# Three residual tiles kept on chip through the attention, thirteen moved through five row buffers

**Profile.** The page is one execution under the profiler, slowest core; times in us unless marked ns, Lnnn a source line. Parts: engine busy times, 40 slices in busy tenths (PEclk is TensorE's granted clock), DMA queues, the critical chain, the costliest instruction groups (busy, mean ns, idle before and its releaser), DMA issues.

```text
span 1536.6 us, 33032 instructions; the slowest of 8 cores (1501.4 to 1536.6 us)
## 1 busy us (share of the span) xinstructions
PE 1324.7 (86%) x13320; PEld 804.8 (52%) x13320; DVE 494.3 (32%) x1059; ACT 541.6 (35%) x672; POOL 335.5 (22%) x386
## 2 busy tenths in 40 slices
PE   3999888999997988767888557999989979999996
PEld 1545423444444444334445335767767756767674
DVE  4820476871234443425543530111111101111110
ACT  1842523221135878666777411111111101111111
POOL 3330100344001111110100112323232312232321
PEclk9999989999999999787889868999999989999998
DMA  9999999999999999999996483563463694297473
GB/s 200 216 121 110 128 110 110 185 190 118 136 156 111 123 150 142 154 142 148 155 142 111 161 296 106 135 189 55 105 211 59 156 314 113 43 280 211 107 226 64
DMA packets 66452, 229.98 MB, mean 150 GB/s; under 512 B 12992, under 2 KB 14016, under 8 KB 63872
## 3 DMA queue, kind: packets, MB, share of 16 engines
q0 software_dynamic: 53776, 172.55, 67.8%
q1 hardware_dynamic: 12240, 46.93, 9.9%
q10 hardware_dynamic: 288, 8.39, 1.4%
HBM read 520.39 MB, written 109.31 MB: 410 GB/s over the span
## 4 chain that ended last, share of the span: by engine, by line
PE 61%; DMA 24%; DVE 5%; issue 5%; ACT 3%; POOL 0%; SPq 0%; DVEq 0%; POOLq 0%; ACTq 0%
PE PO L791 15%; PE PSQ L773 12%; DMA out<-A 10%; DMA accT<-wb,N 8%; PE PSQ L457 7%; PE PSQ L566 4%; PE PSQ L609 3%; PE PO L631 3%; PE PSQ L545 3%; DMA N<-wb,N 3%; PE PO L661 2%; PE PSQ L513 2%; PE PSQ L562 2%; PE PSQ L574 2%; PE PSQ L570 2%
## 5 line engine op out<-in xcount | busy, mean ns | idle before, releaser
L1350 ACT ACTIVATE N<-PSQ 128x1024 bf16<-128x1024 f32 x272 | 267.1, 1022 | 74.0 <-PE PSQ L609 37.5
L1371 ACT ACTIVATE N<-PSQ 128x512 bf16<-128x512 f32 x156 | 93.2, 597 | 532.7 <-PE PSQ L773 532.7
L773 PE MATMUL PSQ<-A,accT 128*128 128x128 bf16 x2688 | 159.1, 223 | 17.3 <-DMA accT<-wb,N 16.4
L773 PEld LDWEIGHTS PSQ<-A,accT 128*128 128x128 bf16 x2688 | 157.2, 100 | 22.7 <-issue 18.5
L791 PE MATMUL PO<-accT,N 128*128 128x512 bf16 x672 | 153.5, 388 | 15.1 <-DMA accT<-wb,N 15.1
L631 PE MATMUL PO<-accT,N 128*128 128x66 bf16 x2176 | 124.0, 201 | 27.9 <-issue 19.8
L1247 DVE TENSOR_SCALAR N<-PO,N 128x512 f32<-128x512 f32 x78 | 55.0, 747 | 286.6 <-PE PO L791 286.6
L1600 POOL DMA_INDIRECT out<-N x39 | 63.0, 1616 | 357.6 <-DVE N L1247 336.0
L791 PE MATMUL PO<-N 128*128 128x512 bf16 x576 | 131.2, 387 | 9.9 <-DMA N<-wb,N 9.9
L609 PE MATMUL PSQ<-N 64*128 64x256 bf16 (+1 forms) x1392 | 114.8, 263 | 25.5 <-ACT N L1350 15.8
L773 PEld LDWEIGHTS PSQ<-A,N 128*128 128x128 bf16 x2304 | 130.1, 98 | 4.2
(11 more groups left out here) (245 smaller groups left out, 1503.8 us busy)
## 6 DMA issues: line engine op xcount, KB each, us to landing
wb<-w POOLq DMA_DIRECT2D x16, 4096.0 KB, 91.0
accT<-x SPq DMA_DIRECT2D x16, 512.0 KB, 11.1
out<-accT SPq DMA_DIRECT2D x16, 512.0 KB, 16.6
A<-out SPq DMA_DIRECT2D x16, 512.0 KB, 13.9
out<-A SPq DMA_DIRECT2D x16, 512.0 KB, 19.2
accT<-wb ACTq DMA_DIRECT2D x1, 4096.0 KB, 13.1
accT<-wb SPq DMA_DIRECT2D x2, 2048.0 KB, 11.8
N<-wb SPq DMA_DIRECT2D x1, 4096.0 KB, 25.5
```

The lines of the kernel that those rows point to most:

```text
L773: ins = pe.matmul(out=QB[n][:, m * 128:(m + 1) * 128], lhsT=W1R[s][:, u:u + 128], rhs=xT[i % 2][:, kc * 128:(kc + 1) * 128], start=(m == 0 ...
L1350: a.activation(out=PT[n % NP], in_=PSQ[:, (n % 2) * 1024:(n % 2) * 1024 + 1024], func=AF.Exp, scale=0.125).then_inc(sm["a_exp"], 1)
L1371: a.activation(out=hidT[i % 2][:, n * 512:(n + 1) * 512], in_=QB[n], func=AF.Silu).then_inc(sm["a_silu"], 1)
```

**Old kernel.**

| what | value |
|---|---|
| time, median of 3 runs (range) | 1547.31 us (1545.67 to 1547.83) |
| profiled execution: its own time | 1538.21 us |
| its span on the slowest core (core 2) | 1536.6 us |
| spans of the 8 cores | 1501.4 to 1536.6 us |
| busy share of TensorE, ScalarE, VectorE, GpSimd | 86%, 35%, 32%, 22% |
| row tiles: first store, out<-accT | x16, 512.0 KB, 16.6 us to landing |
| row tiles: load, A<-out | x16, 512.0 KB, 13.9 us to landing |
| row tiles: second store, out<-A | x16, 512.0 KB, 19.2 us to landing |
| weight casts, wb<-w | x16, 4096.0 KB, 91.0 us to landing |

**Computes.**

```python
x = x + linear_attention(layernorm(x))         # elu+1 features, 16 heads
x0 = x
h = layernorm(x0)
h = h + mla(rmsnorm(h, g1))                    # 16 heads, latent of 512, causal softmax
h = h + moe(rmsnorm(h, g2))                    # top 2 of 8 experts, hidden size 2048
out = x0 + h
```

**Modification.** Tiles 9, 10 and 11 (`KEEP`) are not stored to `out` and loaded back: they stay in `accT`, in the part between `vOn` and `Wo2`, and are read and updated there. The other thirteen (`MOVED`) go through five row buffers instead of four; the fifth lies in N3, where the ring of attention outputs `OB` shrinks from 8 tiles to 6 (`NO`). A store of a row tile no longer has to land before the next row tile's store can be issued: at tile `qt` the queue waits for the store of tile `qt-2` and loads the tile that takes its buffer.

```diff
+KEEP = (9, 10, 11)
+MOVED = [t for t in range(16) if t not in KEEP]
+RB = 5
...
-    NP, NO = 4, 8
+    NP, NO = 4, 6
...
+    rowbuf = [A4f[:, 0, :], A4f[:, 1, :], A4f[:, 3, :], A4f[:, 2, :], N3[:, 6144:8192].bitcast(F32)]
...
+    def row(t):
+
+        return acc(t) if t in KEEP else rowbuf[MOVED.index(t) % RB]
...
         def rows_begin(qt):
-            v.wait_ge(sm["dYr%d" % (qt % 4)], 16 * (qt // 4 + 1))
+            if qt not in KEEP:
+                i = MOVED.index(qt)
+                v.wait_ge(sm["dYr%d" % (i % RB)], 16 * (i // RB + 1))
...
-            v.tensor_scalar(out=XS[qt % 2], in0=A4f[:, qt % 4, :], scalar1=mv2[:, 2 * qt:2 * qt + 1],
+            v.tensor_scalar(out=XS[qt % 2], in0=row(qt), scalar1=mv2[:, 2 * qt:2 * qt + 1],
...
-            g.tensor_add(out=A4f[:, qt % 4, :], in0=A4f[:, qt % 4, :], in1=XS[qt % 2]).then_inc(sm["g_res"], 1)
+            g.tensor_add(out=row(qt), in0=row(qt), in1=XS[qt % 2]).then_inc(sm["g_res"], 1)
...
-        for t in range(NT):
+        for t in MOVED:
             y.wait_ge(sm["v_res"], 2 * t + 2)
             y.dma_start(out=out[t * 128:(t + 1) * 128, :], in_=acc(t)).then_inc(sm["dYs"], 16)
-        y.wait_ge(sm["dYs"], 16 * NT)
-
-        def y_rows(qt):
-            if qt >= 4:
-                y.wait_ge(sm["dOut%d" % (qt % 4)], 16 * (qt // 4))
-            y.dma_start(out=A4f[:, qt % 4, :], in_=out[qt * 128:(qt + 1) * 128, :]).then_inc(sm["dYr%d" % (qt % 4)], 16)
+        y.wait_ge(sm["dYs"], 16 * len(MOVED))
+
+        def y_rows(i):
+            if i >= RB:
+                y.wait_ge(sm["dOut%d" % (i % RB)], 16 * (i // RB))
+            t = MOVED[i]
+            y.dma_start(out=row(t), in_=out[t * 128:(t + 1) * 128, :]).then_inc(sm["dYr%d" % (i % RB)], 16)
 
         y.wait_ge(sm["t_pj"], 48)
-        for qt in range(4):
-            y_rows(qt)
+        for i in range(RB - 1):
+            y_rows(i)
+        y.wait_ge(sm["t_pj"], len(PJ))
+        y_rows(RB - 1)
         for qt in range(NT):
-            if 1 <= qt <= NT - 4:
-                y_rows(qt + 3)
+            if qt - 2 in MOVED and MOVED.index(qt - 2) + RB < len(MOVED):
+                y_rows(MOVED.index(qt - 2) + RB)
             y.wait_ge(sm["v_z"], qt + 1)
             y.dma_start(out=zd[qt * 128:(qt + 1) * 128, :], in_=zb[qt % 3]).then_inc(sm["dZ%d" % (qt % 3)], 16)
             y.wait_ge(sm["g_res"], qt + 1)
-            y.dma_start(out=out[qt * 128:(qt + 1) * 128, :], in_=A4f[:, qt % 4, :]).then_inc(sm["dOut%d" % (qt % 4)], 16)
+            y.dma_start(out=out[qt * 128:(qt + 1) * 128, :], in_=row(qt)).then_inc(
+                sm["dOutK" if qt in KEEP else "dOut%d" % (MOVED.index(qt) % RB)], 16)
         y.wait_ge(sm["t_yl"], 2)
+        y.wait_ge(sm["dOutK"], 16 * len(KEEP))
```

More of the change, by code:

```diff
@@ L37 @@
     "dWk", "dWv", "dWq", "dG1", "dG2", "dWdkv", "dWo", "dWq2", "dWuk", "dWuv", "dWo2", "dPad",
-    "dCast0", "dCast1", "dCast2", "dCast3", "dCast4", "dCast5", "dCast6", "dCast7", "dYs", "dYr0", "dYr1", "dYr2", "dYr3", "dOut0", "dOut1", "dOut2", "dOut3", "dZ0", "dZ1", "dZ2", "dZg0", "dZg1", "dZg2", "dZg3", "dZg4", "dZg5",
+    "dCast0", "dCast1", "dCast2", "dCast3", "dCast4", "dCast5", "dCast6", "dCast7", "dYs", "dYr0", "dYr1", "dYr2", "dYr3", "dYr4", "dOut0", "dOut1", "dOut2", "dOut3", "dOut4", "dOutK", "dZ0", "dZ1", "dZ2", "dZg0", "dZg1", "dZg2", "dZg3", "dZg4", "dZg5",
     "dFirst1", "dFirst2", "dFirst3", "dFirst4", "dW1A", "dW1B", "dW2A", "dW2B", "dY",
@@ L933, in vector_program @@
             if kind == "v":
-                v.wait_ge(sm["dYs"], 16 * NT)
+                v.wait_ge(sm["dYs"], 16 * len(MOVED))
                 v.wait_ge(sm["a_norm"], NT)
@@ L1236, in tokens_out @@
             v.tensor_copy(out=xT[i % 2], in_=XB[i % 2]).then_inc(sm["v_xt"], 1)
-        v.wait_ge(sm["dOut3"], 16 * 4)
+        v.wait_ge(sm["dOut2"], 16 * 3)
         tokens_out(0)
@@ L1319, in scalar_program @@
             if kind == "v":
-                a.wait_ge(sm["dYs"], 16 * NT)
+                a.wait_ge(sm["dYs"], 16 * len(MOVED))
                 a.wait_ge(sm["a_norm"], NT)
@@ L1483, in gpsimd_program @@
         g.dma_start(out=Wuv, in_=wd["fWuv"].rearrange("(k p) n -> p k n", p=128)).then_inc(sm["dWuv"], 16)
-        g.wait_ge(sm["dYs"], 16 * NT)
+        g.wait_ge(sm["dYs"], 16 * len(MOVED))
         g.wait_ge(sm["a_norm"], NT)
@@ L1581, in gpsimd_program @@
         g.wait_ge(sm["dZ2"], 16 * 5)
-        for q in range(3):
-            g.wait_ge(sm["dOut%d" % q], 16 * 4)
+        g.wait_ge(sm["dOut0"], 16 * 3)
+        g.wait_ge(sm["dOut1"], 16 * 3)
+        g.wait_ge(sm["dOut3"], 16 * 2)
+        g.wait_ge(sm["dOut4"], 16 * 2)
+        g.wait_ge(sm["dOutK"], 16 * len(KEEP))
         g.wait_ge(sm["dPad"], 32)
@@ L1598, in gpsimd_program @@
             else:
-                g.wait_ge(sm["dOut3"], 16 * 4)
+                g.wait_ge(sm["dOut2"], 16 * 3)
             g.indirect_dma_start(out=out, out_offset=Row(ap=tokI[:, BLOCK[i]:BLOCK[i] + 1], axis=0), in_=ysc[i % YB],
```

**Outcome.** Faster: a run takes 1.4% less time than it did.

| | before | after |
|---|---|---|
| time, median of 4 runs each (range) | 1546.49 us (1543.75 to 1547.83) | 1524.61 us (1521.68 to 1527.29) |
| ratio of the times, 95% interval | | 0.986 (0.9837 to 0.9884) |
| profiled execution: its own time, its span | 1538.21 us, 1536.6 us | 1524.86 us, 1523.2 us |
| softmax attention, first exponential to last, mean of the 8 cores (range) | 378.5 us (374.5 to 382.9) | 358.3 us (355.5 to 360.6) |
| last exponential to first expert matmul, mean | 41.9 us | 41.2 us |

A forecast was written before the change was run, and what follows sets the result against it. TensorE and ScalarE were taken to pace the softmax attention, both stopped by VectorE's waits for row tiles. Of 28 to 29 us at stake 25 were counted, the experts' part only shifting: 1547.3 - 25 = 1522 us, range 1509 to 1537 us.

The forecast's parts named there:

- All six waits go: Softmax attention: VectorE's six waits for row tiles, tiles 6 to 11, 57.4 us in all, were all expected gone.
- loads of tiles 5 to 8 would be issued some 20 us earlier: Sync engine's queue in the attention: these loads wait for the store two tiles back, so each is issued some 20 us earlier.
- the margin that was argued for it: Row loads in the attention: issue some 20 us earlier was held to be more than the longest wait, 11.9 us.
- Tiles 9 to 11 need no load: Softmax attention: tiles 9 to 11 need no load, so their waits, among the six, were expected gone.
- 25 us forecast: Softmax attention: gain counted as 25 us, below the 28 to 29 us at stake, as the reference stretch may hold caught-up work.
- 28 to 29 us were at stake: Four attention stretches with the waits: at the next stretch's pace their work takes 131 or 132 us instead of 160.
- The clock: TensorE's clock in the attention, 0.77 where the stall is worst and 0.89 behind it, was claimed already in the sum.
- The other side: Experts' start: first weights come no sooner, stores in flight and shorter ring cost 4 us, ending at 1551 us; slower: chance 0.04.

**Why the prediction was right, and where its sum was off.**

**The main cause.** The kernel became 21.9 us faster (1546.49 to 1524.61 us) because VectorE no longer waits for row tiles in the softmax attention. Before, these waits were 52.6 us on the mean of the cores, and the attention took 378.5 us; now there are none, and it takes 358.3 us, 20.2 us less. The waits came from a chain in the sync engine's queue: each load and each store was issued only when the last store had landed (257.4 us of waits on core 2, now 12.4 us). That it is this and not the smaller traffic is shown by runs: with all sixteen tiles moved as before, but five buffers and two stores in flight, the ratio was 0.9897 and, compared again, 0.986, against 0.986 and 0.9887 for the whole change. The mean span of the eight cores fell by 18.7 us with all tiles moved and by 21.0 us with the whole change.

**"All six waits go": right.** No core has one left. It was forecast that loads of tiles 5 to 8 would be issued some 20 us earlier; on core 2 it was 19, 31, 38 and 38 us. One store freed of the other shortens the chain by a step for every tile, so the lead adds up. That was needed. The forecast looked only at when a load is issued, and a load that now stands behind a store in the queue landed 25.9 us after its issue and not 13.8 us (medians). By these numbers a lead of 20 us at issue is some 8 us at landing (an estimate), less than the waits for tiles 6 and 7 on core 2, 8.6 and 11.2 us. With the leads of 31 and 38 us the load of tile 6 landed at 577.8 us, 8.0 us before VectorE read it, and that of tile 7 at 598.4 us, 10.1 us before. So the outcome was as forecast, but by this estimate the margin that was argued for it would not have been enough. With the queue's order changed alone, and four buffers, 37.1 us of waits stayed.

**"Tiles 9 to 11 need no load": true, but not needed.** Without kept tiles their loads are also in time. Keeping them alone took the waits for these three away and gave a ratio of 0.9936; beside the other two parts it adds nothing that these runs resolve. So the parts overlap: alone they took 9.9 us (order), 15.6 us (kept tiles) and 16.7 us (fifth buffer) off the mean span, 42.2 us if they added up, and together 21.0 us.

**The size: 25 us forecast, 21.9 us measured.** The mechanism was right and the term of the sum was a little too large. It came from one core: by the pace of the stretch behind the waits, 28 to 29 us were at stake on core 2, cut to 25 us. Core 2 did lose 27.4 us of attention in this pair of profiles (382.9 to 355.5 us), and its pace came out as taken, 32.05 us of ScalarE's work in 40 us against 32.3. But core 2 had the largest waits of the eight, 57.4 us against a mean of 52.6, and the time is that of the slowest core of each run. A single core also scatters: among the four profiles without any such wait its attention takes from 355.5 to 368.6 us. Over the timed runs core 2's whole span fell by 20.6 us (1537.1 to 1516.5 us), no more than that of the mean core. Cores 3 and 7, which ended last after the change in the profile, lost only 20.4 and 16.7 us. The mean over the cores, 20.2 us, is the better base.

**Why 52.6 us of waits are worth 20 us.** TensorE runs on for some time when VectorE stops. The trace of before shows it around one wait, of 11.87 us, on core 2 (start us, us, engine, line, operation; in brackets the idle time before it and what ended it). VectorE:

```profile
679.07 0.31 DVE L1052 TENSOR_SCALAR hotV<-N 128x128 bf16<-128x128 bf16 x1
691.25 0.81 DVE L1092 TENSOR_SCALAR stg<-A,mv,rs 128x1024 f32<-128x1024 f32 x1 [11.87 <-DMA A<-out]
```

TensorE in the same stretch:

```profile
684.95 0.39 PE L609 MATMUL PSQ<-N 64*128 64x256 bf16 x4
685.27 0.42 PE L631 MATMUL PO<-accT,N 128*128 128x66 bf16 x8
685.53 0.38 PE L661 MATMUL PO<-accT,stg 128*128 128x512 bf16 x1
694.11 0.36 PE L673 MATMUL PO<-gwb,WSb 128*128 128x8 bf16 x8 [8.20 <-DVE scrF L1117]
694.40 0.61 PE L609 MATMUL PSQ<-N 64*128 64x256 bf16 x4
...
698.49 0.39 PE L609 MATMUL PSQ<-N 64*128 64x256 bf16 x4
```

VectorE stops at 679.4 us and TensorE at 685.9 us, 6.5 us later; then it stands 8.20 us, as VectorE goes on at 691.25 us and needs 2.9 us more until TensorE's next input is there. So of this wait of 11.87 us all but 3.7 us reach TensorE, and many short waits are cheap. Counting only the part of each wait above 4 us gives 28.4 us before, 12.7 with the order alone, 6.1 with kept tiles alone and 3.2 with the fifth buffer alone (means of the cores). Against the kernel before, this part fell by 15.7, 22.3 and 25.2 us, and by 28.4 us with order and fifth buffer together; the mean span fell by 9.9, 15.6, 16.7 and 18.7 us, 0.63 to 0.70 us for each us. By the full waits the same price would be 0.64, 0.43, 0.38 and 0.36 us, so they do not fit as well. The 4 us are chosen for the fit; the 3.7 us of the one wait above agree with them, and no other wait was taken apart so.

**The clock.** After its 8.20 us of idle, TensorE needs 0.61 us for a group of four matmuls that took 0.39 us before and takes 0.39 us again from 698.5 us on. Three stretches of the same core say why (length; busy PE, PEld, DVE, ACT, POOL, with counts; granted clock as a share of full speed; DMA share; GB/s):

```profile
685.90:694.10 8.20, 0.01 (x1) 0.02 (x1) 2.64 (x9) 0.59 (x1) 0.00 (x0) 0.64 0.99 128
694.10:698.40 4.30, 4.29 (x49) 3.07 (x49) 3.63 (x22) 3.07 (x5) 1.53 (x3) 0.50 1.05 178
698.50:704.00 5.50, 4.99 (x88) 3.06 (x87) 5.19 (x12) 5.01 (x6) 1.43 (x1) 1.00 1.06 148
```

The clock fell while TensorE idled; behind the wait it is at 0.50, the lower of its two levels (1.2 GHz), and from 698.5 us at 1.00 (2.4 GHz). The granted clock from 560 to 720 us was 0.86 before and is 0.94 on this core. The Trainium skill (TensorE: Matmul & The Clock Gate, "HAM oscillation — how this bites in real kernels") describes this: a wait for data lets the clock gate throttle, and the work behind it starts cold. This trace agrees. The forecast took its pace from the measured stretches, which hold the lower clock already, and rightly did not add it.

**The other side did not come.** The danger named was that the experts' first weights would not come sooner. The time from the last exponential to the first expert matmul stayed at 41 us (41.9 and 41.2), so the start of the experts moved forward with the attention. The smaller output ring, six tiles instead of eight, shows no new wait of VectorE: in front of the line that writes to the ring (1090) it idles 0.5 us in all on core 2, as before in front of the same line (1082); the kernel with only the fifth buffer, which has that ring too, was faster, not slower. The shorter ring was not tried alone, without the fifth buffer.

**What to carry to other kernels.**

When a ring of buffers is refilled by one queue, look at what each issue waits for: a load that stands behind the landing of the last store runs at the pace of landings (20 to 28 us a tile here), however many bytes there are. One more buffer, or a wait for the store before the last, breaks it; here the wait for the store before the last gave 0.6% alone and the buffer 0.9%, of 1.4% for the whole change, and the traffic saved by keeping tiles on chip gave nothing that these runs resolve beside them. Look at landing times again after the order of a queue is changed: a load moved behind a store took 25.9 us and not 13.8 us. Price a wait of a helper engine by where the main engine stops, not by its length, and take it from all cores and several runs: the mean core had 52.6 us of waits and gained 20.2 us, while the one core of the page showed 27.4 us.

**What was not expected of the hardware.**

The time to landing follows the place in the queue more than the amount that is moved. Issues from 500 to 720 us, core 2 (count, KB each, median us to landing), before:

```profile
out<-A SPq DMA_DIRECT2D x9, 512.0 KB, 19.4
A<-out SPq DMA_DIRECT2D x8, 512.0 KB, 13.8
zd<-WSb SPq DMA_DIRECT2D x6, 256.0 KB, 18.6
```

And after:

```profile
out<-A SPq DMA_DIRECT2D x8, 512.0 KB, 17.6
A<-out SPq DMA_DIRECT2D x7, 512.0 KB, 25.9
zd<-WSb SPq DMA_DIRECT2D x8, 256.0 KB, 13.0
```

The load was the first of a tile's three transfers and is now issued just behind the store: it takes 25.9 us instead of 13.8 us, and the store 17.6 instead of 19.4 us. The store of `zb` (256 KB, `zd`) went from the second place of the three to the first, and from 18.6 to 13.0 us: in second place it took longer than a load of twice its size in first. The variants agree. Where each load still waits for the last store to land, and so comes first, it took 13.9 us (kept tiles alone) and 13.8 us (fifth buffer alone); where it follows the store at once, 23.6 us (order alone) and 25.2 us (order and fifth buffer). The kernel with the order alone differs from the kernel before only in this order and in which store a load waits for. The forecast had not foreseen this. With five buffers it did no harm; with four it left loads late. The weight casts hold the other queue through this stretch, with 81.9% of the engines' time against 16.6% for the row queue before. The Trainium skill (DMA: Bandwidth & Descriptors, "Queues, rings and completion order") says that each DMA engine takes turns between the queues that have work, a packet at a time. The long landings of 512 KB agree with it, but no run here took the casts away.
